# Dynamic convolution with batch norm: the order of loads in SyncE's list

## What was changed

SyncE's list alone is reordered; the other engines' instructions stay as they are. Tiles 0 to 3 of a sample now go out in a row, with channels 0 and 1 of the next sample behind tiles 0 and 1. Channels 2 and 3 stand behind tile 4, channels 4 and 5 behind tile 5, and channel t behind tile t from 6 on. In the first sample channels 0 and 1 stand behind tile 2. In the last sample, the early reads of raw results stand behind tile t + 4 where they stood behind tile t.

```diff
-            def tile(b, t, slot, channels):
-                n = TILES * b + t
...
-                if not fixed(n) or n >= 3:
-                    sp.wait_ge(x_spread, n - 2)
-                load_x(b, t, slot)
...
-                for c, s in channels:
-                    sp.wait_ge(pool_summed, CI * (b + 1) + c - 1)
-                    load_channel(b + 1, c, 2 + s, pool_loaded[s])
-
-            def sample(b, i):
...
-                tile(b, 0, 0, [])
-                tile(b, 1, 1, [(0, 0), (1, 1)])
-                tile(b, 2, 0, [(2, 0), (3, 1)])
-                with sp.Fori(1, TILES // 2 - 2) as j:
-                    tile(b, 2 * j + 1, 1, [(2 * j + 2, 0)])
-                    tile(b, 2 * j + 2, 0, [(2 * j + 3, 1)])
-                tile(b, TILES - 3, 1, [(CI - 2, 0)])
-                tile(b, TILES - 2, 0, [(CI - 1, 1)])
-                tile(b, TILES - 1, 1, [])
+            def next_channel(b, c, s):
+                sp.wait_ge(pool_summed, CI * b + c - 1)
+                load_channel(b, c, 2 + s, pool_loaded[s])
+
+            def first_tiles(b):
+                for t in range(4):
+                    sp.wait_ge(x_spread, TILES * b + t - 2)
+                    load_x(b, t, t % 2)
+                    if t < 2 and not (fixed(b) and b == B - 1):
+                        next_channel(b + 1, t, t)
+
+            def other_tiles(b):
+                for t in (4, 5):
+                    sp.wait_ge(x_spread, TILES * b + t - 2)
+                    load_x(b, t, t % 2)
+                    for s in range(2):
+                        next_channel(b + 1, 2 * t - 6 + s, s)
+
+                def tile(t, s):
+                    sp.wait_ge(x_spread, TILES * b + t - 2)
+                    load_x(b, t, s)
+                    next_channel(b + 1, t, s)
+
+                with sp.Fori(3, TILES // 2 - 1) as j:
+                    for s in range(2):
+                        tile(2 * j + s, s)
+                for t in range(TILES - 2, TILES):
+                    tile(t, t % 2)
...
             def last_sample(b):
...
+                first_tiles(b)
                 for t in range(TILES):
-                    tile(b, t, t % 2, [])
+                    if t + 4 < TILES:
+                        sp.wait_ge(x_spread, TILES * b + t + 2)
+                        load_x(b, t + 4, t % 2)
```

More of the change, by code:

```diff
@@ L358, in sample @@
-            def sample(b, i):
-                if fixed(b) and b == B - 1:
-                    last_sample(b)
-                    return
-                tile(b, 0, 0, [])
-                tile(b, 1, 1, [(0, 0), (1, 1)])
-                tile(b, 2, 0, [(2, 0), (3, 1)])
-                with sp.Fori(1, TILES // 2 - 2) as j:
-                    tile(b, 2 * j + 1, 1, [(2 * j + 2, 0)])
-                    tile(b, 2 * j + 2, 0, [(2 * j + 3, 1)])
-                tile(b, TILES - 3, 1, [(CI - 2, 0)])
-                tile(b, TILES - 2, 0, [(CI - 1, 1)])
-                tile(b, TILES - 1, 1, [])
+            def next_channel(b, c, s):
+                sp.wait_ge(pool_summed, CI * b + c - 1)
+                load_channel(b, c, 2 + s, pool_loaded[s])
@@ L372, in last_sample, with sample @@
+            def sample(b):
+                first_tiles(b)
+                other_tiles(b)
             def last_sample(b):
                 early = [(0, 0, c) for c in range(QUAD)] + [(n, None, c) for n in (1, 2) for c in range(QUAD)]
+                first_tiles(b)
                 for t in range(TILES):
-                    tile(b, t, t % 2, [])
+                    if t + 4 < TILES:
+                        sp.wait_ge(x_spread, TILES * b + t + 2)
+                        load_x(b, t + 4, t % 2)
@@ L391, in last_sample @@
                             read_half(n, half, c)
-            all_samples(sp, sample)
+            load_x(0, 1, 1)
+            sp.wait_ge(first_spread, 1)
+            load_x(0, 2, 0)
+            sp.wait_ge(last_summed, 1)
+            for s in range(2):
+                next_channel(1, s, s)
+            sp.wait_ge(x_spread, 1)
+            load_x(0, 3, 1)
+            other_tiles(0)
+            with sp.Fori(1, B - 1) as b:
+                sample(b)
+            last_sample(B - 1)
             sp.wait_ge(x_spread, B * TILES - 1)
```

## The program it belongs to

```python
B, CIN, COUT, H, W, K, KS = (8, 32, 32, 512, 512, 4, 3)
pooled = x.mean(axis=(2, 3))
att = softmax(pooled @ w_att.T + b_att, axis=1)
k_comb = einsum('bk,koiuv->boiuv', att, kernels)      # one kernel per sample
out = conv of each x[b] with k_comb[b], 'SAME'
mean, var = out.mean(axis=(0, 2, 3)), out.var(axis=(0, 2, 3))
return maximum((out - mean) * gamma * rsqrt(var + EPS) + beta, 0)
```

## Where the time went without the edit

| what | value |
|---|---|
| median of 3 runs | 4235.3 us (4234.86 to 4238.08) |
| profiled execution, its span | 4236.02 us, 4234.2 us |
| busy over the span: TensorE, ScalarE, VectorE | 2833.6, 2747.3, 2317.0 us |
| TensorE busy in 1180 to 1540 us (a sample, pooled beside), granted clock | 347.05 of 360 us, 0.98 |
| TensorE busy in 2620 to 2980 us (nearly all of the last sample, nothing pooled), granted clock | 358.48 of 360 us, 1.00 |
| transfers in 1180 to 1540 us, and in 3050 to 4234 us | 276 GB/s, 427 GB/s |

### One profiled run, no edit

One profiled execution on the slowest core, in us unless ns is written; L12 is line 12 of the kernel. 1 busy time (PEld: TensorE's weight loads), 2 busy tenths in 40 slices (PEclk: granted clock), 3 DMA queues, 4 the chain that ended last, 5 costly groups with the idle time before them and its releaser, 6 DMA issues.

```text
span 4234.2 us, 43456 instructions
## 1 busy us (share of the span) xinstructions
PE 2833.6 (67%) x12374; PEld 2335.0 (55%) x12374; DVE 2317.0 (55%) x2784; ACT 2747.3 (65%) x2347; POOL 3.5 (0%) x13
## 2 busy tenths in 40 slices
PE   1899899989989998998999899999400000000000
PEld 1788788878878887887888788888300000000000
DVE  2677777877878887787878778878300000000000
ACT  6677677767767767776777777666544444444444
POOL 0000000000000000000000000000000000000000
PEclk6999999999999999999999999999755555555555
DMA  9788788788878878887887888865899999999999
GB/s 370 260 288 287 244 289 292 258 272 289 291 244 287 290 256 276 289 283 248 292 288 240 292 289 272 260 223 193 328 427 430 428 429 428 429 429 428 429 429 414
DMA packets 294333, 1343.45 MB, mean 317 GB/s; under 512 B 45600, under 2 KB 45856, under 8 KB 181280
## 3 DMA queue, kind: packets, MB, share of 16 engines
q1 hardware_dynamic: 237856, 805.99, 56.0%
q10 hardware_dynamic: 56448, 537.14, 30.4%
HBM read 805.55 MB, written 536.87 MB: 317 GB/s over the span
## 4 chain that ended last, share of the span: by engine, by line
PE 58%; DMA 15%; another core or an unknown queue 10%; ACT 9%; issue 3%; SPq 2%; DVE 2%; ACTq 1%; DVEq 0%
PE ps L942 58%; DMA out_dram<-arena 6%; ACT arena L629 4%; DMA out_dram<-x_tile 4%; DMA x_tile<-in_x_dram 3%; ACT x_tile L629 2%; DMA arena<-in_x_dram 2%; SPq L295 1%; ACT arena L462 1%; ACT spread_x L490 1%; DMA head<-raw_conv 1%; SPq L417 1%; DVE rest L756 0%; ACTq L636 0%
## 5 line engine op out<-in xcount | busy, mean ns | idle before, releaser
L490 ACT ACTIVATE spread_x<-x_tile 64x1024 f32<-64x1024 f32 x1016 | 1161.8, 1143 | 334.6 <-ACT arena L505 171.0
L942 PE MATMUL ps<-head,w_head 128*128 128x512 f32 x4096 | 1107.4, 392 | 67.4 <-DVE head L752 63.6
L942 PE MATMUL ps<-rest,w_head 128*128 128x512 f32 x4096 | 1104.1, 392 | 22.9 <-DVE rest L761 22.9
L942 PE MATMUL ps<-head,w_rest 128*128 128x512 f32 x4096 | 1102.4, 391 | 0.0
L942 PEld LDWEIGHTS ps<-head,w_head 128*128 128x128 f32 x4096 | 774.5, 190 | 234.1 <-DVE head L752 66.6
L942 PEld LDWEIGHTS ps<-rest,w_head 128*128 128x128 f32 x4096 | 771.6, 189 | 191.4 <-DVE rest L761 31.3
L942 PEld LDWEIGHTS ps<-head,w_rest 128*128 128x128 f32 x4096 | 773.9, 189 | 162.1
L766 DVE BATCH_NORM_STATS2 stats<-arena 128x512 f32 (+1 forms) x1024 | 641.3, 682 | 374.4 <-ACT arena L505 373.6
L505 ACT ACTIVATE arena<-ps 128x1024 f32<-128x1024 f32 x512 | 519.4, 1020 | 422.6 <-PE ps L942 421.5
L756 DVE TENSOR_TENSOR rest<-spread_x,head 128x2048 fp32r<-128x2048 f32 x256 | 586.8, 2292 | 8.5
L462 ACT ACTIVATE arena<-arena 128x2048 f32<-128x2048 f32 x255 | 488.8, 1917 | 29.8 <-DMA arena<-in_x_dram 24.6
(11 more groups left out here) (94 smaller groups left out, 278.6 us busy)
## 6 DMA issues: line engine op xcount, KB each, us to landing
arena<-in_x_dram SPq DMA_DIRECT2D x256, 1024.0 KB, 5.3
raw_conv<-arena ACTq DMA_DIRECT2D x256, 1024.0 KB, 7.2
x_tile<-in_x_dram SPq DMA_DIRECT2D x2032, 128.0 KB, 4.9
out_dram<-arena ACTq DMA_DIRECT2D x82, 2048.0 KB, 14.6
ahead<-raw_conv SPq DMA_DIRECT2D x30, 4096.0 KB, 68.9
out_dram<-x_tile ACTq DMA_DIRECT2D x41, 2048.0 KB, 14.6
head<-raw_conv SPq DMA_DIRECT2D x14, 4096.0 KB, 68.9
rest<-raw_conv SPq DMA_DIRECT2D x14, 4096.0 KB, 68.9
```

The source lines that it names most:

```text
L490: last = nc.scalar.activation(to, of, ACT.Copy)
L942: last = nc.tensor.matmul(ps[:, 4 * slot + bank, :], w[:, s, :], part[:, s % 2, row:row + 2, :].rearrange("p w c -> p (w c)"), start=(i == ...
```

## On the chip

Faster: a run takes 2.5% less time than it did.

The changed kernel takes 4130.34 us (median of 4 runs, 4129.94 to 4132.47), the kernel before beside it 4236.69 us: a ratio of 0.975, with a 95% interval of 0.9733 to 0.9767. It is faster by 106 us.

What follows compares the result with a forecast made beforehand. The prediction took TensorE to bound the convolution stage and DMA the last stage, which keeps its length. Its terms summed as 4235.3 - 63.6 - 5 = 4167 us, 8 times in 10 between 4154 and 4184 us.

Steps and rivals of the forecast that it cites:

- this path: Sample start: tile 3 queues behind channels 2 and 3, tile 4 behind channel 4; the delay reaches TensorE through ScalarE's late sums.
- 63.6 us for head: TensorE's seven waits for VectorE's head, about 9.1 us at the start of each sample; all 63.6 us go.
- 5 us of those for rest: TensorE's fifteen waits for rest, 22.9 us: about 5 us go; the 1.68 us wait at 1222.55 stays.
- The way to slower that was named: Sample start: ScalarE stops at sums of channels 2 and 3, 4.8 us more in seven samples, 4269 us; slower: chance 0.03.

## Review

### Why the direction was right and the size was not

**The cause.** The gain comes from the start of each of the seven samples that are convolved while the next one is pooled. Before, SyncE's list held tile 3 behind two channels whose turn came only with ScalarE's sums, and tile 4 behind a third. ScalarE idled 11.64 and then 8.13 us, VectorE 12.97 us for ScalarE's copy of a result out of PSUM, TensorE 9.76 us for head (head and rest are the two parts into which VectorE splits a tile). The forecast named this path, all but VectorE's wait for the copy, and the runs bear it out: with tile 3 alone moved ahead the kernel took 4151.4 us; with everything changed but tile 3, 4187.4 us; before 4236.9 us and after 4130.3 us. Neither move gives the whole. The two delays cost more together than one by one: TensorE's wait for head was 2.7 us a sample with tile 3 alone late, one wait of 3.1 us in the whole run with tile 3 alone on time, and 9.1 us a sample with both late. ScalarE spreads a tile two steps ahead of its convolution, and that lead takes up a part of one delay; that the second delay finds the lead used up is an argument from these waits, not shown by itself.

**The term that failed: the price of TensorE's stop.** The forecast took off recorded waits alone, 63.6 us for head and 5 us of those for rest, 68.6 us. Measured were 106. The 63.6 us for head went in full. Three terms were missing or too small:

- 26.7 us of busy time, left out altogether: the matmuls behind a stop were counted at full speed. Behind the 9.76 us wait the granted clock was 0.50, and groups of four matmuls took up to 2.08 instead of 1.07 us. TensorE's busy time fell from 2833.6 to 2806.9 us with the same 12374 instructions. About 2.6 us of the 26.7 are no slower matmuls, by an estimate: the last matmul before a stop counts 0.16 us more than one that another follows (0.39 against 0.227 us; three times 0.227 and 0.39 make the 1.07 of a group), and there are 16 stops fewer. With ten extra matmuls in the wait's last 4.6 us, one sample kept full speed behind it, and five groups took 4.66 instead of 6.57 us; in the other six long groups came again behind the wait for rest, and that kernel took 4234.6 us, next to nothing less than 4236.9. The section "What's actually happening" of "TensorE: Matmul & The Clock Gate" in the Trainium skill says that the array's clock is set by how busy TensorE has recently been; the rows here agree, 0.50 behind the wait and 0.95 in the 10 us after that.
- The waits for rest: 5 us were allowed, 10.9 went (22.9 to 12.0 us). The forecast gave no row for the 5; seven waits of 1.68 us that stay leave 11.1 of the 22.9. Each wait for head had one for rest of 1.51 us behind it, for VectorE makes rest 3.58 us after head; these seven belonged to the same stop. The seven at the start of each later sample, while VectorE finishes the statistics of the sample before, stayed, as forecast.
- 3.6 us, one wait for a copy out of PSUM in the first sample, left out.

63.6 + 10.9 + 3.6 + 26.7 = 104.8 us, and the convolution ended 105.0 us earlier.

**What would have shown it beforehand.** These are the windows of the kernel before, one with a sample start and pooling beside it, one nearly all in the last sample, with nothing pooled:

```profile
1180.00:1540.00 360.00, 347.05 (x1516) 285.69 (x1515) 283.54 (x337) 270.80 (x257) 0.00 (x0) 0.98 0.81 276
...
2620.00:2980.00 360.00, 358.48 (x1582) 296.28 (x1581) 293.06 (x351) 223.54 (x207) 0.00 (x0) 1.00 0.68 221
```

In 360 us TensorE got through 1516 matmuls in one and 1582 in the other. 66 of 1582 are 15.0 us of 360, and seven times that is 105 us, the gain to within 2 us. The busy times, 347.05 and 358.48 us, gave only 11.4 us a sample, as a slow matmul counts as busy.

**The way to slower that was named**, that channels 2 and 3 come so late behind tile 4 that ScalarE stops at their sums, did begin: ScalarE now waits for these channels, 0.82 and 3.50 us at the start of one sample, and 46.6 instead of 24.6 us for channels in all. It cost nothing that shows: in the convolution TensorE has no wait left but the 12.0 us for rest.

### What to carry to other kernels

In an engine's list of loads, order them by the time at which each one's wait ends: one that waits long holds up all behind it, also those whose buffers have long been free. When the engine that bounds a stage stops, don't price the stop by its recorded wait; count the instructions done in equal windows with and without it, which takes in the slow ones behind the wait as well. A short stop is not cheap either: with tile 3 alone late the waits for head were 2.7 us instead of 9.1, yet TensorE's busy time still was 21.0 of the 26.7 us longer. And try a suspected cause both ways, alone on the old kernel and taken out of the new one: here moving tile 3 alone gained 85.5 us and leaving it out of the whole change lost 57, and only the pair showed that the two delays cost 28 us more together than one by one.

### What the runs showed of the hardware

A stop need not be long to be followed by long matmuls. In the kernel before, a wait of 1.68 us at the start of one sample was followed by groups of 1.19 and 1.08 us, at a granted clock of 1.00 (1222.5 to 1226 us), and one of 1.95 us in another by 1.46 and 1.91 us, at 0.50 (1954.45 to 1957 us):

```profile
1953.20 1.46 PE L942 MATMUL ps<-rest,w_head 128*128 128x512 f32 x4 [1.95 <-DVE rest L761]
1954.45 1.91 PE L942 MATMUL ps<-head,w_rest 128*128 128x512 f32 x4
1956.16 1.65 PE L942 MATMUL ps<-head,w_head 128*128 128x512 f32 x4
```

From start to start, four matmuls of 128x512 take 1.71 us in the long groups (1954.45 to 1956.16), 427 ns each, and 0.907 us in the undisturbed ones, 227 ns each. The section "Wait — 56ns, not 53.3ns?" of the same page of the Trainium skill gives 426.7 and 215.7 ns for back-to-back matmuls of 512 columns at the two levels: the lower one agrees, and at the full one these matmuls are 11 ns slower. No run here shows why.
